# A two-stage graph network kernel: all edge tiles permuted by source block, rows selected by one-hot products instead of gathers, one loop pass of 176 steps per layer

**Profiler page.** How to read it: one execution, slowest core, us unless ns; L and a number is a source line. 1 busy time by engine, 2 the same in 40 slices (tenths; PEclk the granted TensorE clock), 3 DMA queues, 4 the chain that set the end, 5 groups by cost and what they waited for, 6 DMA issues and landing times.

```text
span 6617.0 us, 88816 instructions
## 1 busy us (share of the span) xinstructions
PE 4785.2 (72%) x24401; PEld 3558.4 (54%) x24684; DVE 3028.4 (46%) x8117; ACT 2174.5 (33%) x3585; POOL 2995.9 (45%) x3161
## 2 busy tenths in 40 slices
PE   0376777867777777777777777767777777777789
PEld 0365555645555555555555555545555555555544
DVE  3244444544444444444444444544444444444532
ACT  0133333333333333333333333333333333333322
POOL 5634444444454445444445444444445444445400
PEclk5687777777777777777777777777778777777799
DMA  4452233233233333233333323233333332323300
GB/s 157 137 151 84 83 86 88 82 91 85 82 87 85 85 90 89 80 86 86 86 86 91 85 84 88 85 85 87 85 85 88 86 89 84 86 84 87 87 14 9
DMA packets 324938, 574.64 MB, mean 87 GB/s; under 512 B 73578, under 2 KB 117300, under 8 KB 322996
## 3 DMA queue, kind: packets, MB, share of 16 engines
q1 hardware_dynamic: 202572, 357.07, 17.9%
q0 software_dynamic: 100160, 203.51, 11.5%
q10 hardware_dynamic: 21928, 11.64, 0.6%
HBM read 524.00 MB, written 47.93 MB: 86 GB/s over the span
## 4 chain that ended last, share of the span: by engine, by line
PE 40%; another core or an unknown queue 27%; issue 13%; DVE 10%; DVEq 4%; ACT 4%; POOL 2%; DMA 1%; ACTq 0%; SPq 0%; POOLq 0%
PE ps_w L680 10%; PE ps_h L781 9%; PE ps_a L695 8%; PE ps_a L692 4%; PE ps_pair L894 3%; POOL permuted L551 2%; DVE ex_msg L1428 2%; PE ps_pair L707 2%; DVEq L342 2%; ACT ps_w L1025 1%; DVE aggT L1409 1%; PE ps_a L669 1%; DVE phot L1388 1%; ACT xc L1062 1%
## 5 line engine op out<-in xcount | busy, mean ns | idle before, releaser
L561 POOL DMA_INDIRECT rows<-node_table,src_all x2982 | 2820.5, 946 | 3117.5 <-DVE ex_msg L1428 1937.8
L680 PEld LDWEIGHTS ps_w<-edge_w,hid 128*128 128x128 f32 x8064 | 1336.7, 242 | 1295.6 <-issue 1295.3
L680 PE MATMUL ps_w<-edge_w,hid 128*128 128x128 f32 x8064 | 1392.8, 329 | 719.0 <-ACT ps_w L1025 471.4
L1571 DVE SCALAR_TENSOR_TENSOR hid<-xc,ps_h 128x512 f32<-128x512 f32 x1008 | 690.9, 686 | 1859.5 <-remote 1328.5
L1060 ACT ACTIVATE xc<-ps_h 128x512 f32<-128x512 f32 x1008 | 601.3, 597 | 2648.2 <-remote 1363.6
L781 PE MATMUL ps_h<-buffers,edge_w 112*128 112x512 f32 x2016 | 1347.9, 756 | 86.4 <-DVE hid L1571 46.3
L695 PE MATMUL ps_a<-hot,ex_msg 128*128 128x32 f32 x6048 | 952.1, 306 | 469.7 <-issue 251.2
L695 PEld LDWEIGHTS ps_a<-hot,ex_msg 128*128 128x128 f32 x6048 | 887.8, 226 | 522.6 <-issue 512.8
L1062 ACT ACTIVATE xc<-xc,half_col 128x512 f32<-128x512 f32 x1008 | 727.3, 722 | 32.6
L1025 ACT COPY ps_w<-seed_rows 128x512 f32<-128x512 f32 x1008 | 591.6, 587 | 413.9 <-DVE ex_msg L1428 342.8
L1416 DVE TENSOR_TENSOR aggT<-aggT,ps_a 128x32 f32 x756 | 140.4, 186 | 927.2 <-remote 631.0
(11 more groups left out here) (236 smaller groups left out, 2825.5 us busy)
## 6 DMA issues: line engine op xcount, KB each, us to landing
buffers<-in_attr SPq DMA_DIRECT2D x756, 224.0 KB
buffers<-src_select SPq DMA_DIRECT2D x252, 256.0 KB
buffers<-attr_permuted SPq DMA_DIRECT2D x252, 224.0 KB
rows<-node_table,src_all POOLq DMA_INDIRECT x2982
permuted<-aggT SPq DMA_DIRECT2D x7, 1248.0 KB, 17.6
hid<-permuted SPq DMA_DIRECT2D x42, 208.0 KB
counts<-in_rec SPq DMA_DIRECT2D x4, 1924.0 KB, 35.4
hi_mid<-node_table SPq DMA_DIRECT2D x6, 1280.0 KB
```

Of the source, the lines that this page charges most:

```text
L561: pool.indirect_dma_start(out=rows[:, use % RS, t * F:(t + 1) * F], out_offset=None, in_=table[:, :], in_offset=bass.IndirectOffsetOnAxis( ...
L680: mm = pe.matmul(ps_w[u % 2][:, t * F:(t + 1) * F], hid[:, u % 2, t * P:(t + 1) * P], edge_w[:, EW_W2:EW_W2 + F], start=False, stop=(t == ...
L1571: dve.scalar_tensor_tensor(out=hid[:, i % 2, :], in0=xc[:, i % 2, :], scalar=LOG_MAX, in1=ps_h[i % 2][:, :], op0=ALU.min, op1=ALU.max).the ...
```

**Old kernel.**

| what | value |
|---|---|
| median of 3 runs | 6607.53 us (6602.98 to 6638.46) |
| span of the profiled execution | 6617.0 us |
| TensorE busy (matmul) | 4785.2 us, 72% |
| VectorE, ScalarE, GpSimd busy | 3028.4, 2174.5, 2995.9 us |
| DMA | 574.64 MB, mean 87 GB/s |
| chain that ended last | TensorE 40%, another core or an unknown queue 27%, issue 13%, VectorE 10% |

**Reference program.**

```python
# stage L0, six layers; h: 2500x128, edge_attr: 82500x100
C = 0.5 * (jnp.cos(edge_length * PI / CUTOFF) + 1.0)
C = C * (edge_length <= CUTOFF) * (edge_length >= 0.0)
for l in range(L):
    W = ssp(edge_attr @ mlp_w1[l] + mlp_b1[l]) @ mlp_w2[l] + mlp_b2[l]
    W = W * C[:, None]
    xf = h @ conv_w1[l]
    msg = xf[src] * W
    agg = jax.ops.segment_sum(msg, dst, num_segments=N)
    x2 = agg @ conv_w2[l] + conv_b2[l]
    h = h + (ssp(x2) @ lin_w[l] + lin_b[l])
# x = layernorm(x + h), then stage L1, three layers
for l in range(3):
    agg = jax.ops.segment_sum(h[src], dst, num_segments=n)
    z = (1.0 + eps[l]) * h + agg
    h = jnp.maximum(z @ W1[l] + b1[l], 0.0) @ W2[l] + b2[l]
# x = layernorm(x + h)
```

**Patch.** Every group is now permuted. The setup sorts all 645 edge tiles by source block, in three chunks of 59, 58 and 59 groups (padding included, 176 groups in all), with a ring of record buffers; turning the groups of one chunk shares the time of scattering the next. In the layers the gathers are gone. Each step selects its rows with four one-hot products and adds four windows of 128 columns instead of one of 32. The destination one-hots are made by GpSimd instead of VectorE. A layer is one pass of 176 steps. TensorE waits for the next step's attributes ahead of the aggregation. The pair counts are one product of 128 columns a tile instead of 640 plus 32. Reads of the node table are split in five.

```diff
-U = 24
+U = 176
-NIT = 7
+NIT = 1
-PT = NP_GROUPS * TPG
-RT = PT - BLOCKS
+CHUNKS = 3
+CHUNK_GROUPS = [59, 58, 59]
+GROUPS = NIT * U
+PT = GROUPS * TPG
+PARTS, RING = 8, 3
...
         def _(sp):
+            clear(0)
+            for r in range(RING):
+                load_records(r)
+            for k in range(1, CHUNKS):
+                clear(k)
+            wait_table(sp, 16 * EARLY, 16)
+            for r in range(RING, CHUNKS * PARTS):
+                load_records(r)
+                for g in turned_after(r):
+                    turn_group(g)
+            for g in range(GROUP_FIRST[CHUNKS - 1], GROUPS):
+                turn_group(g)
...
                             uses.wait(mm1_done, u - AS)
-                            if permuted(u):
-                                g = it * J + u // M
...
+                            sp.dma_start(attr[:, u % AS, :], attrp_d[bass.ds(g, 1)].rearrange("a p t -> (a p) t")
+                                         ).then_inc(attr_in[u % AS], 16)
+                            uses.wait(mm2_done, u - AS)
+                            sp.dma_start(select[:, u % AS, :], select_d[bass.ds(g, 1)].rearrange("a p t -> (a p) t")
+                                         ).then_inc(select_in[u % AS], 16)
...
         def _(pool):
-            for t in range(RT):
...
+            for r in range(CHUNKS * PARTS):
+                if r % PARTS == 0:
+                    pool.wait_ge(places_set, r // PARTS + 1)
+                    pool.wait_ge(perm_clear, (r // PARTS + 1) * CLEARS * 16)
+                pool.wait_ge(rec_set, r + 1)
+                pool.sem_inc(gate, 1)
+                for t in range(PART_FIRST[r], PART_FIRST[r + 1]):
+                    pool.indirect_dma_start(
+                        out=perm_d[:, :], out_offset=bass.IndirectOffsetOnAxis(ap=pos_i[:, t:t + 1], axis=0),
+                        in_=rec[:, r % RING, t - PART_FIRST[r], :], in_offset=None).then_inc(scattered[r % RING], 16)
...
-            def gather_group(g, use, table):
-                for t in range(gathers_of(g)):
-                    pool.indirect_dma_start(
-                        out=rows[:, use % RS, t * F:(t + 1) * F], out_offset=None, in_=table[:, :],
-                        in_offset=bass.IndirectOffsetOnAxis(ap=src_all[:, g * TPG + t:g * TPG + t + 1], axis=0),
-                    ).then_inc(rows_in[use % RS], 16)
...
+            def match(uses, u):
+                uses.wait(agg_done, u - 2)
+                pool.sem_inc(gate, 1)
+                for t in range(TPG):
+                    op = pool.tensor_scalar(phot[:, u % 2, t, :], pwin_now[:, :], prel_now[:, u * TPG + t:u * TPG + t + 1],
+                                            pcut_now[:, u * TPG + t:u * TPG + t + 1], ALU.is_equal, ALU.mult)
+                op.then_inc(phot_done, 1)
...
         def _(pe):
             def second_product(uses, it, u, layer):
-                if permuted(u):
-                    select_rows(uses, it, u, layer)
+                select_rows(uses, it, u, layer)
...
             def aggregate(uses, u):
                 uses.wait(msg_done, u)
-                if u % M == 1:
-                    uses.wait_permuted(hot_done, u)
+                uses.wait_step(phot_done, u)
                 uses.wait(add_done, u - 1)
                 for t in range(TPG):
-                    if permuted(u):
-                        mm = pe.matmul(ps_a[:, t * PWIN:(t + 1) * PWIN], msg[:, u % 2, t * F:(t + 1) * F], phot[:, t, :],
-                                       start=True, stop=True)
-                    else:
-                        mm = pe.matmul(ps_a[:, 0:WIN], msg[:, u % 2, t * F:(t + 1) * F], hot[:, (u % M - 1) * TPG + t, :],
-                                       start=(t == 0), stop=(t == TPG - 1))
+                    mm = pe.matmul(ps_a[:, t * PWIN:(t + 1) * PWIN], msg[:, u % 2, t * F:(t + 1) * F], phot[:, u % 2, t, :],
+                                   start=True, stop=True)
...
             def count_tile(uses, q):
-                for first in range(0, NB * WIN, 512):
-                    end = min(first + 512, NB * WIN)
-                    pe.matmul(ps_c[:, first:end], low_hot[:, q % 2, :], pair_hot[:, q % 2, first:end],
-                              start=(t == 0), stop=(t == TPG - 1), skip_group_check=True)
...
+                pe.matmul(ps_t[q % 2][:, 0:PWIN], src_hot[:, t, :], dst_hot[:, t, :],
+                          start=True, stop=True).then_inc(tile_counted[t], 1)
...
+                            if i + 1 < U:
+                                uses.wait_attr(i + 1)
+                                uses.wait(ssp_done, i - 1)
                             if i >= 4:
                                 aggregate(uses, i - 4)
...
         def _(act):
-                            if u >= 2 and permuted(u - 2):
+                            if u >= 2:
                                 keep_picked(uses, u - 2)
...
         def _(dve):
             def add_window(uses, u, it):
+                starts = load_starts(mybir.EngineType.DVE, pbase_i, it * (U * TPG) + (u * TPG + PAD), START_MAX)
+                uses.wait(agg_done, u)
+                uses.wait(add_done, u - 1)
+                for t in range(TPG):
+                    window = aggT[:, bass.ds(starts[t], PWIN)]
+                    if t:
+                        uses.wait_step(part_added[t - 1], u)
+                    dve.tensor_tensor(window, window, ps_a[:, t * PWIN:(t + 1) * PWIN], ALU.add
+                                      ).then_inc(part_added[t] if t < TPG - 1 else add_done[u % M], 1)
             def message(uses, u):
                 uses.wait(mm2_done, u)
+                uses.wait_step(picked_done, u)
+                dve.tensor_tensor(msg[:, u % 2, :], ps_w[u % 2][:, :], picked[:, u % 2, :], ALU.mult
+                                  ).then_inc(msg_done[u % M], 1)
...
```

More of the change, by code:

```diff
@@ L66, with chunk_of @@
 START_MAX = N
-NCOL = N + WIN
+NCOL = -(-(N + PWIN) // F) * F
 AGG = N + PWIN
 NB = NP // P
-PAD = 2 * TPG
-AHEAD = NCH
+PAD = 5 * TPG
 LEAD = M
 PRIME = 2
-EARLY_AT = [3, 5, 6]
+STEP_PRIME = 5
+ADD_LAG = 6
+def chunk_of(g):
+    return max(k for k in range(CHUNKS) if GROUP_FIRST[k] <= g)
+SPOT = 22
+SPOTS = U // SPOT
+assert SPOTS * SPOT == U
+EARLY_AT = [min(s for s in range(NIT * SPOTS) if chunk_of(max(0, s * SPOT - ADD_LAG)) >= k) + n for k, n in ((1, 0), (2, 0), (2, 1))]
 EARLY = len(EARLY_AT)
-ADD_LAG = 6
+PIECE = BLOCKS // NCH
+assert PIECE * P == CH
+assert PIECE * NCH == BLOCKS and all(((c + 1) * PIECE - 1) * BLK + P <= (c + 1) * CH for c in range(NCH))
 COUNT_MAX = 255
-LOW = P
-RANK_BLOCKS = 3
+RANK_BLOCKS = 2
 RANK_CHUNKS = [(b, min(b + RANK_BLOCKS, BLOCKS)) for b in range(0, BLOCKS, RANK_BLOCKS)]
@@ L93, with gnn_program @@
 GW_W1, GW_W2, GW_B1, GW_B2, GW_EPS, GW_N = 0, F, 2 * F, 2 * F + 1, 2 * F + 2, 2 * F + 3
-COUNT_STEP = [4, 4, 5, 6, 8, 9, 10, 11, 13, 13, 14, 15, 17, 18, 19, 20]
+COUNT_STEP = [step for step in range(U) if 4 <= step % SPOT < SPOT - 1][:BT]
 assert len(COUNT_STEP) == BT
[L99 to L111, removed]
+def gnn_program(nc, xT_d, srcc_d, dst_d, plan_d, ew_d, rec_d, edge_w_d, b2_d, first_w_d, node_w_d, gin_w_d,
                 ident_d, iota_d, out_d):
@@ L374, in ready, with ready_steps @@
                 return self
+            def ready_steps(self, *uses):
+                for u in uses:
+                    self.reg(U, u + 1 + STEP_PRIME)
+                return self
             def reg(self, each, index, scale=1):
@@ L403, in wait_select, with wait_table, wait_scattered, turned_after @@
             def wait_select(self, u):
[L404 to L417, removed]
+                self.eng.wait_ge(select_in[u % AS], self.reg(J, u // M + 1, 16))
         def tiles_at(i):
             return [q for q in range(BT) if COUNT_STEP[q] == i]
+        def wait_table(eng, early, late):
+            eng.wait_ge(table_in, early)
+            for s in late_in:
+                eng.wait_ge(s, late)
+        def wait_scattered(eng, r):
+            done = sum(PART_FIRST[q + 1] - PART_FIRST[q] for q in range(r % RING, r + 1, RING))
+            eng.wait_ge(scattered[r % RING], done * 16)
+        def turned_after(r):
+            k, p = r // PARTS, r % PARTS
+            if not k:
+                return range(0)
+            first, n = GROUP_FIRST[k - 1], CHUNK_GROUPS[k - 1]
+            return range(first + p * n // PARTS, first + (p + 1) * n // PARTS)
+        def counted_until(step):
+            return sum(at < step for at in COUNT_STEP) // TPG
         def nodes_in(c):
@@ L457, in _, with clear, load_records @@
             sp.wait_ge(agg_clear, 1)
[L458 to L465, removed]
+            def clear(k):
+                zeros = perm_d[SLOT_FIRST[k] * P:SLOT_FIRST[k + 1] * P, :].rearrange("(p a) r -> p (a r)", p=P)
+                n = CHUNK_GROUPS[k] * TPG * REC // CLEARS
+                for c in range(CLEARS):
```

(114 more changed lines are left out.)

758 lines of the change are left out of this document (371 added, 387 removed).

**Effect.** New time over old: 0.8805, so faster.

| what | before | after |
|---|---|---|
| median of 3 runs | 6607.53 us | 5821.18 us (5811.72 to 5826.44) |
| span of the profiled execution | 6617.0 us | 5819.5 us |
| setup, to the first edge product | 373 us | 1326 us |
| six layers | 5934 us | 4165 us |
| stage L1 and the norms | 310 us | 329 us |

The ratio is 0.8805 with a 95% interval of 0.8777 to 0.8832. Forecast were about 6,200 us, with 5,850 us as the low end of the range: the direction was right, the saving was 786 us instead of 407.

The account below looks back on a forecast made before the run. TensorE's work was taken to set the layers' undisturbed pace, with stops from gathers and a low clock on top. 6,607 - 1,170 (layers) + 745 (setup) + 20 (tail) = about 6,200 us; range 5,850 to 6,900 us.

Parts of the forecast that it names:

- Stops come with the gathers: Layers: stops of up to 8 us come with GpSimd's gathers; without them most stops go and the 1.2 GHz clock recovers.
- Fetching of instructions as the cause of the stops: Layers, strongest rival: stops stay at half weight, a step takes 5.1 us, time near 7,050 us; slower overall had 0.27.
- the six turns a layer: Layers: six loop turns a layer listed among what the change removes, with no time given for them.
- A step of 4.3 us: Layers: a step falls from 5.86 to 4.3 us; 176 steps plus 30 us, 4,740 us for six, saving about 1,170.
- The setup: Before the layers: grows from 375 to about 1,120 us, by 745 us, starts and waits included.
- The price of a scatter: Setup: each of 645 tiles scattered at 1.30 us, so 840 us against 192.
- turning runs under the scatters: Setup: turning groups is hidden beneath the scattering, except for the last chunk.
- The last chunk: Setup: turning its 59 groups at roughly 2.2 us takes about 130 us, against 125 for all 42 before.
- The tail: After the layers: counting sums add about 20 us.
- The lesser risks: Layers: VectorE at some 3.6 us a step, and GpSimd's one-hots of unknown price.
- The sum: Whole kernel: 6,607 - 1,170 + 745 + 20 = about 6,200 us, faster with chance 0.70.

**Why the direction was right and the amount was wrong.**

**The main cause.** The kernel got faster because the indirect gathers left the layers. Issued four for each of three steps in four, in back-to-back runs 1.25 us apart, they stopped ScalarE and VectorE, in one traced stop for 7 and 10 us and at the longest for 21 us, and TensorE behind them, and in those layers the granted clock was 0.78. With the gathers alone taken out of the kernel before, loop and products unchanged, it took 4529 us against 6647, so they cost 2,117 us, and the clock rose to 0.97. The changed kernel's layers took 4,165 us against 5,934, a saving of 1,769 us: about 2,090 from the gathers (5,934 - 3,842, the layers of the kernel without them), less about 320 for everything else together, of which 48 more steps at 3.71 us are 178. Of the 1,769 us, 953 went to the longer setup and 18 to the tail: 6,617 - 1,769 + 953 + 18 = 5,819 us.

**Stops come with the gathers: right.** The prediction took the 8 us stops, in which GpSimd alone went on, to come with the gathers, from an unrolled stretch without gathers that ran at full clock. Taking them alone out bears it out (4529 us against 6647). The conditions were narrower than it said: with one gather in a gathered step instead of four the kernel took 4527 us, nothing above no gathers, and none of the 244 stops of ScalarE of 4 us or more was left. The stops were also longer than the 8 us that the forecast read from a stretch of 160 us: up to 21 us.

**Fetching of instructions as the cause of the stops: refuted.** This was the named way to a slower kernel (7,050 us). The kernel before as straight code of 168 steps, gathers kept, took 6484 us, with the same 0.78 clock and 28% of the chain in unplaced waits; without gathers and with the loop it took 4529 us. The trace of the kernel before says the same: three stops of ScalarE, of 7.1 to 9.4 us, ended at 3007.5, 3081.1 and 3152.1 us, and no packet of an instruction queue moved from 2990 to 3037, from 3061 to 3090 or from 3135 to 3181 us. Looping has a price of its own: the kernel after in passes of 44 steps took 6003 us, 8 to 10 us for each added turn. The Trainium skill, "Runtime: NRT & Kernel Launch", section "Instruction fetch mechanics", says that a taken branch to a target outside the two blocks in store must wait for a DMA fetch of the target; the trace agrees: at one such turn TensorE stood 5.64 us at "issue", and six packets of the instruction queues moved in the 7 us around it, against one in the 7 us from 3060 us on. The forecast had no price in us for the six turns a layer.

**A step of 4.3 us: too long, the largest error.** It stands 0.18 us above one permuted step of the kernel before, which took 4.12 us. In a stretch with counts the new step took 3.71 us, a difference of 0.59. The 4.12 us held 0.39 us between second product and aggregation for the old count products of 640 and 32 columns, which the change cuts to 128; the counts and all else cost 3.71 - 3.54 = 0.17 us in the new step, so 0.22 us of the error is there. The products were taken at 0.94 + 0.89 + 0.89 + 1.01 = 3.73 us and run at 3.54 us without gaps: 0.19 us. The old trace had these shorter times too, 0.86 us for the first product at 3115.95 us and 0.89 us for the others. The 0.18 us on top for wider adds and the like was not needed: TensorE went on without gaps. Over 1,056 steps 0.59 us is 623 us; what a layer takes beside them, its end and some products of the node table within it, was 41 us instead of 30 (694 - 176 x 3.71), which gives 66 back, and the rounding of 787 to 790 us a layer adds 19. Together that is the 575 us between the 4,740 us forecast for the layers and the 4,165 measured.

**The setup: too small by about 200 us.** Forecast were 745 us more, measured 953. The price of a scatter, 1.30 us, was right (844 us for all 645). The step that failed is that they would follow each other without a wait, 840 us in all: they took 1,099 us, because GpSimd, after each 26 or 27 tiles, had to wait for the next part of the records, 255.5 us in all, a term that the forecast put at nothing. All else in the setup grew by 46 us, where the forecast had 97 us for turning, starts and waits (745 - 648). The second half of that step, that turning runs under the scatters, held in part: VectorE and ScalarE were stopped there too. Timelines of VectorE, of GpSimd and of SyncE in the setup after:

```profile
384.03 0.86 DVE L1411 TENSOR_SCALAR xc<-iota,hid 128x128 f32<-128x128 int16 x4
404.79 0.17 DVE L1407 COPY buffers<-hid 128x4 f32<-128x4 f32 x1 [19.90 <-remote]
418.98 0.21 DVE L1348 SCALAR_TENSOR_TENSOR counts<-counts 128x27 f32<-128x27 f32 x1 [7.66 <-DMA counts<-in_rec]
```

```profile
401.45 0.95 POOL L579 DMA_INDIRECT permuted<-counts  x1 [0.30 <-issue]
420.20 0.95 POOL L579 DMA_INDIRECT permuted<-counts  x1 [17.80 <-DVEq L1353]
```

```profile
408.44 0.48 SPq L475 DMA_DIRECT2D counts<-in_rec  x1
```

VectorE stands 19.90 us and starts 2.4 us after the last scatter of a run ended (402.40 us); GpSimd then stands 17.80 us. The row names VectorE as its releaser, but VectorE needs only some 0.4 us to fill a part, from 418.98 us on. What came late is the load of the records: SyncE issued nothing from 385.6 to 404.7 us, then transfers of the turned groups, and this load only at 408.44 us, and VectorE waited for it; over the setup it waited 216.3 us in 19 waits for such loads. So here the run of scatters stopped the turning, and the turning then held up the next scatters, where the forecast let the two overlap. The stop looks like those with the gathers: of 31 stops of ScalarE of 4 us or more at an unplaced releaser, 16 ended inside a run of scatters and 13 from 3.9 to 4.4 us behind one. That scatters cause them was not tried by a run of its own; the trace shows that they come together. The last chunk, 59 groups at roughly 2.2 us forecast, took 140 us or 2.4 us each, close.

**The tail: right.** 20 us forecast, 18 measured. **The lesser risks did not bind.** VectorE was forecast at some 3.6 us a step; it was busy 3,021 us in 1,056 steps, 2.9 us each. GpSimd's four one-hots took 4 x 0.791 = 3.16 us of a step of 3.54 to 3.71 us: under the pace, by little.

**The sum.** The layers saved 599 us more than forecast (1,769 against 1,170: 575 in the new layers, 24 because the old ones took 5,934 and not 5,910 us), the setup took 208 more and the tail 2 less. From 6,202 us that leaves 5,809, and 10 more because the profiled execution of before took 6,617 instead of 6,607 us: 5,819 us, below the low end of the range. Both sizes came from rows that don't show the new work: a step with the old counts in it, and scatters with nothing to wait for between them. That the setup's error ran against the step's is luck; the step alone would have put the time 208 us lower still.

**What stays open.** How a run of indirect DMAs holds the other engines up is not settled. The rows' lateness is ruled out (6726 us with VectorE neither waiting for them nor reading them) and so are the bytes (6655 us with 64-byte rows against 6673). No instruction packet moved in the three stops named above, so a late fetch was not their cause. A lock between VectorE and GpSimd doesn't fit a ScalarE that stood for 7.11 us. The Trainium skill, "SBUF — State Buffer", section "Who interferes with whom", has only the port pair of VectorE and GpSimd as shared and says that ScalarE never waits on anyone there; by that rule too this stop has another cause. Whether it is the delivery of semaphores or something else, whether GpSimd's issuing or the packets do it, whether an unbroken run is needed, and at what number between one and four a gathered step it sets in, was not tried.

**What to carry to other kernels.**

When several engines stop together while GpSimd issues indirect DMAs back to back, take those DMAs out, or thin them, in one experiment before pricing anything else; the cost is not in their bytes and not in the wait for them. When a step is priced from one good step of the old trace, subtract what the change removes from that step, and add the products' bare times as a second estimate: here the 3.54 us of the bare products and the 4.12 us of the old step bracket the measured 3.71. When one engine waits for parts that others load and fill, price the load that sits in a queue behind other transfers, not only the engine that gives the signal: here VectorE gave it, 0.4 us of work, and the load was late.

**What the runs showed of the hardware that was not expected.**

- Indirect DMAs at four a gathered step cost 2,117 us in 2,982; at one a gathered step nothing could be seen (4527 against 4529 us).
- Of 244 stops of ScalarE of 4 us or more in the layers with gathers, 108 ended inside a run of them and 33 from 2.3 to 2.6 us behind one. They hit VectorE as well, and the same kind stands in the trace of the scatters to DRAM. With one gather a gathered step there was none.
- VectorE stood 19.90 us in a run of scatters, and the wait of GpSimd behind it, 17.80 us, was for a load that SyncE could only issue once the stop was over.
- A turn of a loop whose body is 44 steps cost 8 to 10 us. At one of them TensorE stood 5.64 us, and the products behind it ran at a granted clock of 0.50, 1.2 GHz. The Trainium skill, "Advanced Engine Details and Errata", section "Control Flow Timing", gives 51 ns for a branch and 108 ns for a compare-and-branch; the measured turn decides here, and the branch is the small part of it.
- The same one-hot (128x128 f32, two operations) took GpSimd 791 ns and VectorE 349 ns. Four of them, 3.16 us, fit under a step of 3.54 us with little to spare; in steps below 3.16 us GpSimd would set the pace.
